# Slots placed right behind the choice, shared halves of 384 and 320 columns, and GpSimd's low parts in halves, in a decoder layer's expert stage

## The chip, the cores and the metric

One core of one Trainium2 chip runs the whole program. The metric is the device time of one execution in microseconds; of several executions the median is taken. TensorE does matrix products, VectorE (DVE) and ScalarE (ACT) elementwise work, GpSimd (POOL) elementwise work and indirect transfers, and SyncE (SP) issues most transfers.

## The reference

A decoder layer on 2048 tokens of 512 channels: attention with quantised weights, a long convolution against a context, and a mixture of experts, each followed by an addition and a layer norm. The change lies in the last:

```python
gates = softmax(xf @ router_w.T)                 # 8 experts
topv, topi = top_k(gates, 2)                     # two experts of each token, their gates renormalised
# each expert: silu(xf @ wg) * (xf @ wu) @ wd, with 352 hidden columns
routed = sum over experts of y * g[:, None]
shared = silu(xf @ sg) * (xf @ su) @ sd          # 704 hidden columns, every token
out = layernorm(x + routed + shared)
```

## The kernel before

Precision is float32. Each matrix operand is split into a high part, rounded for TensorE (`wh`, `xh`, `hh`, float32r), and a low part, the difference (`wl`, `xl`, `hl`); a product is three matmuls: high by high, low by high and high by low. ScalarE makes the high parts, VectorE the low ones.

The last `nc.Block` (L1423) holds this stage. Tokens come in 8 chunks of J = 256 (two tiles of 128). A **job** is one weight set of F = 352 hidden columns on 256 rows: a gate product and an up product in three column tiles of 128, 128 and 96 (`FT`, tile f), 24 matmuls a tile (`gate_and_up`, L2238), then silu and product (`gated`, `hidden`: `sil`, `hr`, `hh`, `hl`, L1711 to L1973), then a down product of 18 matmuls (`down`, L2271). TensorE does the gate and up part of a job and then the down part of the job before it.

The shared expert's 704 columns are two such sets of 352 (u = 0 and 1), so each chunk is two jobs. The order of the work is written out by hand for each engine:

1. Chunk 0's two jobs (j0, j1), between the layer norm before this stage and the router's logits of all chunks. In each of six steps f TensorE does one column tile, turns the next chunk's tokens (L2157), computes a chunk's logits (`logits`, L2189) and turns them back (`turn_logits`, L2198). VectorE adds the convolution (L1825), makes the statistics (`variance`, L1831 to L1837) and the scales (`scales2`, L1843 to L1847), and the low parts of the tokens (L1962) and of the hidden tiles (L1973). GpSimd takes the first guess of the reciprocal root (`rstd_guess`, L1621) and makes the low parts of the two shared weight sets, each matrix in one go (`low_part`, L1615), the down matrix in two instructions.
2. `choose` (L1854 to L1879) on VectorE, when the logits of the last chunk, 7, are turned: softmax, two largest, `both` and the gate factors. Chunk 7's logits stand behind the down product of j0, and their turn behind the first column tile of the next job.
3. Jobs j2 to j7: chunks 6, 7 and 1. `prefix` (L2204) on TensorE counts the pairs ahead of each token, behind job j2. `place` (L1882 to L1950) on VectorE follows j2's hidden tiles and turns the counts into the slot of each pair (`slot_i`) and the expert of each routed job (`exp_i`).
4. When `slot_i` is there, GpSimd scatters the token rows to DRAM (`xg`, 32 indirect transfers, L1641). When all have landed, SP loads the rows of the first routed jobs (`xrow`, L1561), and TensorE turns the first of them inside j7, behind its first column tile (`turn_slots`, L2165).
5. 23 routed jobs; each loads the weights of its expert to the staging tiles `stg`, ScalarE and VectorE split them (L1679, L1955).
6. Chunks 2 to 5 through the shared expert, two jobs each, beside the gathers of the routed results (L1650), sums and the last layer norm.

SP, GpSimd and the others each take their own list in order; a wait holds all that stands behind it on that engine. Before the change, these lines set the order of the last chunk on TensorE:

```python
turn_chunk(7); logits(6); turn_logits(5)
down(j0); logits(7); turn_logits(6)
passes(job, after={2: prefix})       # inside j2, behind its tile 0: turn_logits(7)
```

Of the kernel before, what the change touches and what calls it, by code (L numbers as in the profile page):

```python
# [9 lines left out]
F32 = mybir.dt.float32  # L10
# [14 lines left out]
def build(nc, A):  # L25
# [36 lines left out]
    with ExitStack() as ctx:  # L62
# [986 lines left out]
        top = nc.sbuf_usable_end // 32 * 32 - 4 * (2 * KC * F + NF * C + C + P)  # L1049
# [26 lines left out]
        with nc.Block() as block:  # L1076
            @block.sync
            def _(sp):
# [21 lines left out]
                sp.dma_start(stg[0][:], A["sg"][:, 0:F].rearrange("(k p) f -> p k f", p=P)).then_inc(s_stg[0], 16)  # L1100
                sp.dma_start(stg[1][:], A["su"][:, 0:F].rearrange("(k p) f -> p k f", p=P)).then_inc(s_stg[1], 16)
                full = F // P
                sp.dma_start(stg[2][:, 0:full, :], A["sd"][0:full * P, :].rearrange("(k p) c -> p k c", p=P)).then_inc(s_stg[2], 16)
                sp.dma_start(stg[2][0:F - full * P, full, :], A["sd"][full * P:F, :]).then_inc(s_stg[2], 16)
# [205 lines left out]
        slots = sb("slots", [P, NT, E])  # L1310
        before_t = sb("before_t", [P, NT, E])
# [40 lines left out]
        le = sb("le", [P, RJOBS, E])  # L1352
# [3 lines left out]
        slot_f = sb("slot_f", [P, 2, NT])  # L1356
        slot_i = sb("slot_i", [P, 2, NT], I32)
        gate = sb("gate", [P, 2, NT])
# [64 lines left out]
        with nc.Block() as block:  # L1423
# [18 lines left out]
            class Job:  # L1442

                def __init__(self, kind, c, n, e, u, wset, wp, x, xe, xn, turns, own_d, next_gu, after=None):
# [6 lines left out]
                    self.x, self.xe, self.xn = x, xe, xn  # L1451

# [23 lines left out]
            def passes(job, after):  # L1476

                prev = job_first(1)
                for i in range(2, FIRST_R):
                    j = job_first(i)  # L1480
                    job(j, prev)
                    if i in after:
                        after[i]()
                    prev = j
                job(job_r(0), prev)
                job(job_r(1), job_r(0))
# [19 lines left out]
            def split_rows(i):  # L1506

                if i < 2:
                    return [(slice(0, P), slice(0, KC))]
                return [(slice(0, P), slice(0, F // P)), (slice(0, F % P), slice(F // P, NF))]  # L1510
# [14 lines left out]
            def _(sp):  # L1525
                def gate_up(n, wg, wu):

                    for i, w in enumerate((wg, wu)):
                        sp.wait_ge(wlo_gu, 2 * (n - 1) + i + 1)
                        sp.dma_start(stg[i][:], w.rearrange("(k p) f -> p k f", p=P)).then_inc(s_stg[i], 16)  # L1530

                def down_weights(n, wd):
                    sp.wait_ge(wlo_d, n)
                    full = F // P
                    sp.dma_start(stg[2][:, 0:full, :], wd[0:full * P, :].rearrange("(k p) c -> p k c", p=P)).then_inc(s_stg[2], 16)
                    sp.dma_start(stg[2][0:F - full * P, full, :], wd[full * P:F, :]).then_inc(s_stg[2], 16)
# [15 lines left out]
                def shared_gate_up(n, u):  # L1552
                    gate_up(n, A["sg"][:, u * F:(u + 1) * F], A["su"][:, u * F:(u + 1) * F])

                def shared_down(n, u):
                    down_weights(n, A["sd"][u * F:(u + 1) * F, :])
# [53 lines left out]
            def _(pool):  # L1610

                def low_part(n, i):
                    pool.wait_ge(whi_gu if i < 2 else whi_d, 2 * n + i + 1 if i < 2 else n + 1)
                    for r, k in split_rows(i):
                        ins = nc.gpsimd.tensor_tensor(wl[n][i][r, k, :], stg[i][r, k, :], wh[n][i][r, k, :].bitcast(F32), ALU.subtract)  # L1615
                    ins.then_inc(wlo_gu if i < 2 else wlo_d, 1)
# [18 lines left out]
                pool.wait_ge(yT_ps, NT)  # L1635
                low_part(1, 2)
# [30 lines left out]
            def _(act):  # L1667
# [7 lines left out]
                def high_part(n, e, i):  # L1675

                    act.wait_ge(s_stg[i], (16 if i < 2 else 32) * (n + 1))
                    for r, k in split_rows(i):
                        ins = nc.scalar.activation(wh[e][i][r, k, :], stg[i][r, k, :], ACT.Copy)  # L1679
# [28 lines left out]
                def gated(j, f):  # L1708
                    w = FT[f][1]
                    act.wait_ge(gu_ps, NF * j.n + f + 1)  # L1710
                    nc.scalar.activation(sil[0:w, f, :], psum[0:w, f, 0:J], ACT.Silu).then_inc(sil_ready, 1)  # L1711
# [68 lines left out]
                passes(job, after={})  # L1780
# [11 lines left out]
            def _(dve):  # L1792
# [57 lines left out]
                def choose():  # L1850
# [23 lines left out]

                    link(tt(tot, top, top2, ALU.add))
# [76 lines left out]
                def low_part(n, e, i):  # L1952
                    dve.wait_ge(whi_gu if i < 2 else whi_d, 2 * n + i + 1 if i < 2 else n + 1)
                    for r, k in split_rows(i):
                        ins = tt(wl[e][i][r, k, :], stg[i][r, k, :], wh[e][i][r, k, :].bitcast(F32), ALU.subtract)  # L1955
# [10 lines left out]
                def hidden(j, f):  # L1966
                    w = FT[f][1]
# [3 lines left out]
                    tt(hr[0:w, f, :], sil[0:w, f, :], psum[0:w, f, J:2 * J], ALU.mult).then_inc(hr_ready, 1)  # L1971
                    dve.wait_ge(hh_ready, NF * j.n + f + 1)
                    tt(hl[j.e][0:w, f, :], hr[0:w, f, :], hh[j.e][0:w, f, :].bitcast(F32), ALU.subtract).then_inc(hl_ready, 1)  # L1973
# [154 lines left out]
                passes(job, after={2: place})  # L2128
# [5 lines left out]
            def _(pe):  # L2134
# [90 lines left out]
                def gate_and_up(j, f):  # L2225
                    f0, w = FT[f]
# [4 lines left out]
                    if not (isinstance(j.n, int) and j.n == 0):  # L2231
                        pe.wait_ge(hr_ready, NF * j.n + f + 1 - NF)
                    for i in range(2):
                        if f == 0:
                            pe.wait_ge(wlo_gu, 2 * j.wset + i + 1)
                        for k in range(KC):
                            for ww, xx in ((wh, xh), (wh, xl), (wl, xh)):
                                ins = mm(psum[0:w, f, i * J:(i + 1) * J], ww[j.wp][i][:, k, f0:f0 + w], xx[j.xe][:, k, :],  # L2238
# [107 lines left out]
```

## Time and profile before

| | us |
|---|---|
| median of three runs | 1049.16 |
| lowest and highest | 1047.33, 1050.04 |
| the profiled execution | 1053.57 |
| its span, first to last instruction | 1051.80 |
| TensorE busy (mean granted clock 0.953) | 941.8 (90%) |
| VectorE, ScalarE, GpSimd busy | 759.4, 471.5, 343.5 |

The profiled execution is one of its own, so its time stands beside the runs' median. Starts are us from the first instruction. Shares of busy time are averages over stages with different limits; what a stage is bound by is read from that stage. "PE" is TensorE's matmuls, "PEld" its weight loads, which overlap them; "x18" counts instructions; names stand as out<-in. The clock is given as a share of full speed.

### The profile page before, as it was taken

To read this page: it belongs to the slowest core of one execution; us is meant where nothing else is said; L and a number is where in the kernel's file an instruction comes from. 1 tells how busy PE (TensorE), PEld (TensorE's weight loads), DVE (VectorE), ACT (ScalarE), POOL (GpSimd) and SP (SyncE) were. 2 spreads that over 40 slices of the span, in tenths; PEclk is the share of its full clock that TensorE was granted. 3 is DMA by queue.
4 is the path that set the end of the run, shared out by engine and by line. 5 is a ranking of instruction groups with operands and counts; after the bars stand their busy time and mean duration, and the time that the engine had idled before them with its cause. 6 is when DMAs were issued, how large, how long until landed. Compare 5 with 4: busy or idle time off the path is not lost.

```text
span 1051.8 us, 18640 instructions
## 1 busy us (share of the span) xinstructions
PE 941.8 (90%) x6444; PEld 813.4 (77%) x6460; DVE 759.4 (72%) x1521; ACT 471.5 (45%) x748; POOL 343.5 (33%) x565
## 2 busy tenths in 40 slices
PE   2779998888767999999589989999999999999995
PEld 2557776667646777777577989999999999999993
DVE  7658888887745699999896642667677676765766
ACT  5457657666443100000444222466666665662332
POOL 2344334454342577776431065000000000005332
PEclk9979999999877999999699999999999999999997
DMA  8443245543201233335200075487888878755333
GB/s 322 101 101 73 61 114 141 141 96 98 51 1 45 89 115 128 111 129 171 60 28 1 1 253 200 149 263 252 266 273 281 263 252 283 241 156 152 122 122 119
DMA packets 80593, 153.16 MB, mean 146 GB/s; under 512 B 7592, under 2 KB 35368, under 8 KB 80528
## 3 DMA queue, kind: packets, MB, share of 16 engines
q1 hardware_dynamic: 73104, 129.23, 39.8%
q0 software_dynamic: 7424, 23.08, 7.4%
q8 instruction: 40, 0.66, 0.3%
q14 instruction: 25, 0.20, 0.1%
HBM read 98.06 MB, written 33.11 MB: 125 GB/s over the span
## 4 chain that ended last, share of the span: by engine, by line
PE 37%; DVE 8%; POOL 3%; issue 2%; ACT 1%; DMA 1%; DVEq 0%
PE psum L2238 19%; PE psum L2271 12%; POOL xg L1641 3%; PE psum L2249 3%; PE psum L2165 2%; DVE hl L1973 1%; DVE stats L1831 1%; PE psum L2157 1%; DVE xs L1825 1%; DVE xl L1962 1%; DVE n L1843 0%; PE psum L2189 0%; DVE hr L1971 0%; DVE got L2022 0%; ACT hh L1715 0%
## 5 line engine op out<-in xcount | busy, mean ns | idle before, releaser
L1273 PE MATMUL psum<-kv,toep 128*128 128x288 f32 x640 | 155.4, 406 | 0.8 <-ACT cT L1171 0.8
L1273 PEld LDWEIGHTS psum<-kv,toep 128*128 128x128 f32 x640 | 121.5, 190 | 34.5 <-ACT cT L1171 1.0
L1650 POOL DMA_INDIRECT got<-yg,slot_i x32 | 32.3, 1011 | 344.1 <-DMA yg<-yout 302.4
L2238 PE MATMUL psum<-xh,wh_g 128*128 128x256 f32 (+1 forms) x384 | 111.7, 291 | 3.5 <-issue 3.5
L1715 ACT ACTIVATE hh<-hr 128x256 fp32r<-128x256 f32 (+1 forms) x96 | 40.1, 418 | 166.4 <-DVE hr L1971 166.4
L2238 PE MATMUL psum<-xl,wh_u 128*128 128x256 f32 (+1 forms) x384 | 108.9, 284 | 0.0
L2238 PE MATMUL psum<-xl,wh_g 128*128 128x256 f32 (+1 forms) x384 | 108.7, 283 | 0.0
L2238 PE MATMUL psum<-xh,wh_u 128*128 128x256 f32 (+1 forms) x384 | 108.6, 283 | 0.0
L2238 PE MATMUL psum<-xh,wl_u 128*128 128x256 f32 (+1 forms) x384 | 108.4, 282 | 0.0
L2238 PE MATMUL psum<-xh,wl_g 128*128 128x256 f32 (+1 forms) x384 | 108.2, 282 | 0.0
L635 DVE TENSOR_REDUCE cx<-psum 128x3 f32<-128x384 f32 x128 | 67.2, 554 | 39.5 <-PE psum L855 26.4
L2271 PE MATMUL psum<-wh_d,hh 128*128 128x512 f32 (+1 forms) x213 | 85.1, 399 | 4.6 <-DVE hl L1973 4.6
L2271 PE MATMUL psum<-wh_d,hl 128*128 128x512 f32 (+1 forms) x213 | 84.7, 397 | 0.0
L2271 PE MATMUL psum<-wl_d,hh 128*128 128x512 f32 (+1 forms) x213 | 83.9, 394 | 0.0
L1973 DVE TENSOR_TENSOR hl<-hr,hh 128x256 fp32r<-128x256 f32 (+1 forms) x96 | 48.8, 508 | 47.5 <-ACT hh L1715 47.5
L2238 PEld LDWEIGHTS psum<-xh,wh_g 128*128 128x128 f32 (+1 forms) x384 | 69.6, 181 | 5.2 <-issue 4.3
L1178 ACT ACTIVATE kv<-cT 128x256 f32 (+1 forms) x32 | 13.2, 416 | 134.5 <-PE psum L1273 134.5
L2238 PEld LDWEIGHTS psum<-xl,wh_g 128*128 128x128 f32 (+1 forms) x384 | 69.7, 182 | 0.8
L2238 PEld LDWEIGHTS psum<-xh,wl_u 128*128 128x128 f32 (+1 forms) x384 | 70.1, 182 | 0.0
L2238 PEld LDWEIGHTS psum<-xh,wl_g 128*128 128x128 f32 (+1 forms) x384 | 69.9, 182 | 0.0
L2238 PEld LDWEIGHTS psum<-xh,wh_u 128*128 128x128 f32 (+1 forms) x384 | 69.8, 182 | 0.0
L2238 PEld LDWEIGHTS psum<-xl,wh_u 128*128 128x128 f32 (+1 forms) x384 | 69.6, 181 | 0.0
(318 smaller groups left out, 2502.5 us busy)
## 6 DMA issues: line engine op xcount, KB each, us to landing
stg_g<-in_wg SPq DMA_DIRECT2D x23, 704.0 KB, 5.5
stg_u<-in_wu SPq DMA_DIRECT2D x23, 704.0 KB, 5.6
stg_d<-in_wd SPq DMA_DIRECT2D x23, 512.0 KB, 4.0
xg<-zero SPq DMA_DIRECT2D x32, 312.0 KB, 3.7
toep<-krow SPq DMA_DIRECT2D x32, 256.0 KB, 3.4
xrow<-xg SPq DMA_DIRECT2D x16, 512.0 KB, 5.0
yg<-yout SPq DMA_DIRECT2D x16, 512.0 KB, 5.5
qst<-hi SPq DMA_DIRECT2D x48, 128.0 KB, 3.3
```

Source lines behind the costliest of these rows:

```text
L635: ins = nc.vector.tensor_reduce(cx[:, :, h], psum[:, 7 - h % 2, 0:N + P].rearrange("p (a n) -> p a n", n=P), X, ALU.max)
L1178: nc.scalar.activation(kv[e][:, :, DIAG:PAIRN], a[:, :, ds(I * h, I)], ACT.Square).then_inc(kv_sq, 1)
L1273: ins = mm(psum[:, 4 * e + lb, :].rearrange("p (b n) -> p b n", n=YROW)[:, :, 0:PAIRN], toep[e][:, d], kv[e][:, mb * B:(mb + 1) * B, :], s ...
L1641: nc.gpsimd.indirect_dma_start(out=xg_rows, out_offset=bass.IndirectOffsetOnAxis(slot_i[:, w, t:t + 1], 0), in_=xs[:, t, :], in_offset=Non ...
L1650: nc.gpsimd.indirect_dma_start(out=got[i % 2][:, t, w, :], out_offset=None, in_=yg_rows, in_offset=bass.IndirectOffsetOnAxis(slot_i[:, w, ...
L1715: nc.scalar.activation(hh[j.e][0:w, f, :], hr[0:w, f, :], ACT.Copy).then_inc(hh_ready, 1)
L1825: tt(xs[:, u, :], xs[:, u, :], conv_out_bank(u), ALU.add).then_inc(res2, 1)
L1973: tt(hl[j.e][0:w, f, :], hr[0:w, f, :], hh[j.e][0:w, f, :].bitcast(F32), ALU.subtract).then_inc(hl_ready, 1)
L2165: ins = nc.tensor.transpose(psum[:, TR + t, k * P:(k + 1) * P], xrow[r.e][:, t, k * P:(k + 1) * P], ident[:])
L2238: ins = mm(psum[0:w, f, i * J:(i + 1) * J], ww[j.wp][i][:, k, f0:f0 + w], xx[j.xe][:, k, :], start=(k == 0 and ww is wh and xx is xh), sto ...
L2249: ins = mm(psum[:, i, 0:F], xx[j.xe][:, k, 0:P], ww[j.wp][i][:, k, :], start=(k == 0 and ww is wh and xx is xh), stop=(k == KC - 1 and ww ...
L2271: ins = mm(psum[:, DN + t, :], aa[j.e][0:w, f, t * P:(t + 1) * P], ww[j.wp][2][0:w, f, :], start=(f == 0 and aa is hh and ww is wh and (al ...
```

## The change

It does five things. The shared 704 columns are cut into 384 and 320 in place of 352 and 352. In the 320 set the third tile holds 64 up columns and 64 gate columns at once: one matmul serves both, and in its down product the low part of the hidden rows lies under the high part, on partitions 64 to 127, against a second copy of the same weight rows. The weights of gate and up lie in one SBUF tile, and the staging tiles are 384 wide for all sets. GpSimd makes each low part in two halves, each behind a stated point of VectorE's work. Chunk 7's logits come before j0's down product, their turn behind its first six matmuls; `prefix` stands inside j2 behind its tile 0, `place` right behind `choose`, and the gate factors behind `place`. Cut to its core:

```diff
+        HALF = [NF * P, 2 * F - NF * P]
+        MIX = HALF[1] - (NF - 1) * P
-        stg = [sb("stg_g", [P, KC, F]), sb("stg_u", [P, KC, F]), sb("stg_d", [P, NF, C])]
+        stg = [sb("stg_g", [P, KC, HALF[0]]), sb("stg_u", [P, KC, HALF[0]]), sb("stg_d", [P, NF, C])]
...
-            wh.append([sb(f"wh_g{i}", [P, KC, F], F32R), sb(f"wh_u{i}", [P, KC, F], F32R), sb(f"wh_d{i}", [P, NF, C], F32R)])
-            wl.append([sb(f"wl_g{i}", [P, KC, F], F32R), sb(f"wl_u{i}", [P, KC, F], F32R), sb(f"wl_d{i}", [P, NF, C], F32R)])
+            room = max(HALF[i], F)
+            for parts, name in ((wh, "wh"), (wl, "wl")):
+                ug = sb(f"{name}_ug{i}", [P, KC, 2 * room], F32R)
+                parts.append([ug[:, :, room:2 * room], ug[:, :, 0:room], sb(f"{name}_d{i}", [P, NF, C], F32R), ug, ug[:, :, HALF[1]:2 * HALF[1]]])
...
+            def set_width(n):
+                if not isinstance(n, int) or 1 < n < LAST_SET:
+                    return F
+                return HALF[n % 2]
...
-                        sp.dma_start(stg[i][:], w.rearrange("(k p) f -> p k f", p=P)).then_inc(s_stg[i], 16)
+                        if i == 0 and w.shape[1] == HALF[1]:
+                            sp.dma_start(stg[i][:, :, 0:MIX], columns[:, :, HALF[1] - MIX:HALF[1]]).then_inc(s_stg[i], 16)
+                            sp.dma_start(stg[i][:, :, MIX:HALF[1]], columns[:, :, 0:HALF[1] - MIX]).then_inc(s_stg[i], 16)
+                        else:
+                            sp.dma_start(stg[i][:, :, 0:w.shape[1]], columns).then_inc(s_stg[i], 16)
...
-                    sp.dma_start(stg[2][0:F - full * P, full, :], wd[full * P:F, :]).then_inc(s_stg[2], 16)
+                    for at in range(0, 2 * rest if rest == MIX else rest, rest):
+                        sp.dma_start(stg[2][at:at + rest, full, :], wd[full * P:full * P + rest, :]).then_inc(s_stg[2], 16)
...
-                low_part(0, 0)
+                low_half(0, 0, 0)
+                low_half(0, 0, 1)
                 rstd_guess(0)
-                low_part(0, 1)
+                behind_scales(0, 0, 1, 0)
                 rstd_guess(1)
+                behind_scales(1, 0, 1, 1)
                 rstd_guess(2)
-                low_part(0, 2)
+                behind_scales(2, 0, 2, 0)
                 rstd_guess(3)
-                low_part(1, 0)
+                behind_hidden(0, 0, 2, 1)
+                behind_scales(3, 1, 0, 0)
                 rstd_guess(4)
-                low_part(1, 1)
-                for g in range(5, NA):
-                    rstd_guess(g)
+                behind_hidden(1, 1, 0, 1)
+                behind_scales(4, 1, 1, 0)
+                rstd_guess(5)
+                behind_hidden(2, 1, 1, 1)
+                rstd_guess(6)
+                rstd_guess(7)
                 pool.wait_ge(yT_ps, NT)
-                low_part(1, 2)
+                behind_hidden(4, 1, 2, 0)
+                behind_hidden(5, 1, 2, 1)
...
+                def gate_factors():
                     link(tt(tot, top, top2, ALU.add))
...
                 choose()
-                passes(job, after={2: place})
+                place()
+                gate_factors()
+                passes(job)
...
+                    up_at, low = (0, hh[j.e][w:2 * w, f, :]) if j.mixed and f == NF - 1 else (J, hl[j.e][0:w, f, :])
+                    tt(hr[0:w, f, :], sil[0:w, f, :], psum[0:w, f, up_at:up_at + J], ALU.mult).then_inc(hr_ready, 1)
...
+                    if j.mixed and f == NF - 1:
+                        for k in range(KC):
+                            for ww, xx in ((wh, xh), (wh, xl), (wl, xh)):
+                                ins = mm(psum[:, f, 0:J], ww[j.wp][3][:, k, f0:f0 + P], xx[j.xe][:, k, :],
+                                         start=(k == 0 and ww is wh and xx is xh), stop=(k == KC - 1 and ww is wl))
+                        ins.then_inc(gu_ps, 1)
+                        return
...
+                        three = ((hh, wh, w), (hl, wh, w), (hh, wl, w))
+                        if j.mixed and f == NF - 1:
+                            three = ((hh, wh, 2 * w), (hh, wl, w))
...
+                        if after_first and (f, t) == (0, tiles - 1):
+                            after_first()
...
                         if f == 0 and isinstance(j.n, int) and j.n == 2:
-                            turn_logits(NA - 1)
+                            prefix()
...
-                down(j0)
                 logits(7)
                 turn_logits(6)
-                passes(job, after={2: prefix})
+                down(j0, after_first=lambda: turn_logits(7))
+                passes(job)
```

A new `low_half(n, i, half)` waits for ScalarE's high part, subtracts two of the four row blocks (for the down matrix two and then one) and signals the low part after the second; `behind_scales(g, ...)` first waits for the scales of chunk g, `behind_hidden(f, ...)` for hidden tile f of j0 and j1.

## Rows read from the trace of the kernel before

**Rows 1.** Windows: us, busy PE, PEld, DVE, ACT, POOL; PEclk, DMA share, GB/s.
```profile
548.70:561.30 12.60, 12.60 (x107) 11.38 (x104) 10.31 (x29) 8.08 (x14) 1.30 (x2) 1.00 0.00 1
...
611.10:614.50 3.40, 3.40 (x18) 3.40 (x17) 1.20 (x4) 1.10 (x3) 2.49 (x4) 0.51 0.83 208
...
653.50:1019.40 365.90, 365.46 (x2578) 344.35 (x2579) 247.13 (x377) 204.64 (x316) 31.96 (x33) 1.00 0.70 222
```

**Rows 2.** Chain of waits, 604 to 665: start us, us, what.
```profile
607.71 1.13 POOL xg L1641
...
609.15 0.98 POOL xg L1641
...
647.53 2.72 DMA xg<-xs,slot_i
...
655.03 5.68 PE psum L2238 x48
...
660.71 4.13 PE psum L2271 x18
```

**Rows 3.** Timeline of TensorE: start us, us, instruction [idle before it <- releaser].
```profile
609.99 0.35 PE L2238 MATMUL psum<-xh,wh_g 128*128 128x256 f32 x1 [2.71 <-issue]
...
653.93 1.09 PE L2165 MATMUL psum<-ident,xrow 128*128 128x128 f32 x8 [0.48 <-DMA xrow<-xg]
...
1038.30 0.80 PE L2271 MATMUL psum<-wh_d,hh 96*128 96x512 f32 x1 [3.17 <-DVE hl L1973]
```

**Rows 4.** Groups by shape, VectorE, 505 to 570: count, busy us, mean ns, idle before.
```profile
L1973 DVE TENSOR_TENSOR hl<-hr,hh 128x256 fp32r<-128x256 f32 x4 | 9.8, 2452 | 1.9 <-ACT hh L1715 1.9
...
L1843 DVE TENSOR_TENSOR n<-g 128x2 f32<-128x2 f32 x8 | 5.8, 721 | 0.0
...
L1844 DVE TENSOR_TENSOR n<-n,ve 128x2 f32<-128x2 f32 x8 | 2.3, 291 | 0.3
...
L1846 DVE TENSOR_TENSOR rstd<-n,g 128x2 f32<-128x2 f32 x8 | 1.3, 161 | 0.3
```

**Rows 5.** Timeline of VectorE and GpSimd around 540 and 549.
```profile
540.11 3.22 POOL L1615 TENSOR_TENSOR wl_u<-stg_u,wh_u 128x1408 fp32r<-128x1408 f32 x1
...
540.18 3.42 DVE L1973 TENSOR_TENSOR hl<-hr,hh 128x256 fp32r<-128x256 f32 x1 [0.48 <-ACT hh L1715]
...
549.34 0.42 DVE L1973 TENSOR_TENSOR hl<-hr,hh 96x256 fp32r<-96x256 f32 x1 [0.49 <-ACT hh L1715]
```

**Rows 6.** Groups by shape, GpSimd, 505 to 600.
```profile
L1615 POOL TENSOR_TENSOR wl_d<-stg_d,wh_d 128x1024 fp32r<-128x1024 f32 x2 | 4.8, 2395 | 0.0
...
L1615 POOL TENSOR_TENSOR wl_d<-stg_d,wh_d 96x512 fp32r<-96x512 f32 x2 | 2.8, 1382 | 0.0
```

**Rows 7.** Chain of waits, 574 to 584.
```profile
574.34 4.33 PE psum L2271 x18
...
578.67 1.37 PE psum L2189 x12
...
580.04 0.54 PE psum L2198 x4
...
580.57 3.05 PE psum L2238 x24
```

**Rows 8.** Timeline of VectorE, 573 to 608.
```profile
573.49 1.29 DVE L1962 TENSOR_TENSOR xl<-psum,xh 128x512 fp32r<-128x512 f32 x2 [2.41 <-ACT xh L1684]
...
584.20 0.29 DVE L1854 TENSOR_REDUCE t<-psum 128x16 f32<-128x128 f32 x1 [9.42 <-PE psum L2198]
...
589.68 0.29 DVE L1873 TENSOR_TENSOR both<-one,one 128x128 f32<-128x128 f32 x1
...
590.68 0.17 DVE L1879 TENSOR_TENSOR gate<-t,t 128x16 f32<-128x16 f32 x1
...
596.10 2.91 DVE L1891 TENSOR_TENSOR before_t<-before_t,psum 128x8 f32<-128x8 f32 x15
...
607.23 0.18 DVE L1936 CAST slot_i<-slot_f 128x32 int32<-128x32 f32 x1
```

More of the change, by code:

```diff
@@ L1309, in build @@
         both = sb("both", [P, NT, E])
-        slots = sb("slots", [P, NT, E])
-        before_t = sb("before_t", [P, NT, E])
+        slots, before_t = ex, lg
+        le = sb("le", [P, RJOBS, E])
+        slot_f = sb("slot_f", [P, 2, NT])
+        gate = sb("gate", [P, 2, NT])
         upto = sb("upto", [P, E, E])
@@ L1451, in __init__, with tile @@
                     self.x, self.xe, self.xn = x, xe, xn
+                    self.width = F if kind == "r" else HALF[wp]
+                    self.mixed = kind == "m" and wp == 1
+                def tile(self, f):
+                    return f * P, min(P, self.width - f * P)
             def router_buffer(c):
@@ L1474, in job_after, with passes @@
                            turns=u == 1 and n < NJ - 1, own_d=i < 2, next_gu=i == 0)
-            def passes(job, after):
+            def passes(job):
                 prev = job_first(1)
@@ L1504, in row_wise, with loads, weights, split_parts @@
                 return buffer[:].rearrange("p f j -> p (f j)")[:, 0:F]
-            def split_rows(i):
+            def set_width(n):
+                if not isinstance(n, int) or 1 < n < LAST_SET:
+                    return F
+                return HALF[n % 2]
+            def loads(n, i):
+                one = 32 if i == 2 else 16
+                if i == 1:
+                    return one * (n + 1)
+                if not isinstance(n, int):
+                    return one * (n + 1) + 16
+                return one * (n + 1) + 16 * (n > 0) + 16 * (n >= LAST_SET)
+            def weights(parts, e, width, i):
+                return parts[e][4 if i == 0 and width == HALF[1] else i]
+            def split_parts(n, i):
+                w = set_width(n)
                 if i < 2:
-                    return [(slice(0, P), slice(0, KC))]
-                return [(slice(0, P), slice(0, F // P)), (slice(0, F % P), slice(F // P, NF))]
+                    return [(slice(0, P), slice(0, KC), slice(0, w))]
+                if w == F:
+                    return [(slice(0, P), slice(0, F // P), slice(0, C)), (slice(0, F % P), slice(F // P, NF), slice(0, C))]
+                return [(slice(0, P), slice(0, NF), slice(0, C))]
             def acc_row(c, t):
@@ L1675, in high_part @@
                 def high_part(n, e, i):
-                    act.wait_ge(s_stg[i], (16 if i < 2 else 32) * (n + 1))
-                    for r, k in split_rows(i):
-                        ins = nc.scalar.activation(wh[e][i][r, k, :], stg[i][r, k, :], ACT.Copy)
+                    act.wait_ge(s_stg[i], loads(n, i))
+                    for r, k, q in split_parts(n, i):
+                        ins = nc.scalar.activation(weights(wh, e, set_width(n), i)[r, k, q], stg[i][r, k, q], ACT.Copy)
                     ins.then_inc(whi_gu if i < 2 else whi_d, 1)
@@ L1708, in gated @@
                 def gated(j, f):
-                    w = FT[f][1]
+                    _, w = j.tile(f)
+                    gate_at = MIX if j.mixed and f == NF - 1 else 0
                     act.wait_ge(gu_ps, NF * j.n + f + 1)
-                    nc.scalar.activation(sil[0:w, f, :], psum[0:w, f, 0:J], ACT.Silu).then_inc(sil_ready, 1)
+                    nc.scalar.activation(sil[0:w, f, :], psum[gate_at:gate_at + w, f, 0:J], ACT.Silu).then_inc(sil_ready, 1)
                     act.wait_ge(hr_ready, NF * j.n + f + 1)
@@ L1779, in _ @@
                 exponentials()
-                passes(job, after={})
+                passes(job)
                 rounds(act, job)
@@ L1966, in hidden @@
                 def hidden(j, f):
-                    w = FT[f][1]
+                    _, w = j.tile(f)
                     dve.wait_ge(sil_ready, NF * j.n + f + 1)
@@ L2225, in gate_and_up @@
                 def gate_and_up(j, f):
-                    f0, w = FT[f]
+                    f0, w = j.tile(f)
                     if f == 0:
@@ L2237, in gate_and_up @@
                             for ww, xx in ((wh, xh), (wh, xl), (wl, xh)):
-                                ins = mm(psum[0:w, f, i * J:(i + 1) * J], ww[j.wp][i][:, k, f0:f0 + w], xx[j.xe][:, k, :],
+                                at = f0 + MIX if j.mixed and i == 0 else f0
+                                ins = mm(psum[0:w, f, i * J:(i + 1) * J], weights(ww, j.wp, j.width, i)[:, k, at:at + w], xx[j.xe][:, k, :],
                                          start=(k == 0 and ww is wh and xx is xh), stop=(k == KC - 1 and ww is wl))
@@ L2267, in down @@
                     for f, t in order:
-                        f0, w = FT[f]
+                        _, w = j.tile(f)
                         pe.wait_ge(hl_ready, NF * j.n + f + 1)
-                        for aa, ww in ((hh, wh), (hl, wh), (hh, wl)):
-                            ins = mm(psum[:, DN + t, :], aa[j.e][0:w, f, t * P:(t + 1) * P], ww[j.wp][2][0:w, f, :],
+                        three = ((hh, wh, w), (hl, wh, w), (hh, wl, w))
+                        if j.mixed and f == NF - 1:
+                            three = ((hh, wh, 2 * w), (hh, wl, w))
+                        for aa, ww, rows in three:
+                            ins = mm(psum[:, DN + t, :], aa[j.e][0:rows, f, t * P:(t + 1) * P], ww[j.wp][2][0:rows, f, :],
                                      start=(f == 0 and aa is hh and ww is wh and (alone or j.u == 0)),
```

55 lines of the change are left out of this document (32 added, 23 removed).

## The prediction

> **What bounds the kernel now.** I read the windows first. From 653.50 to 1019.40 us TensorE is busy 365.46 of 365.90 us at full clock, VectorE 68% and ScalarE 56% [rows 1]: there only fewer matmuls help. So I asked what sets the 653.50, with the chain of waits [rows 2]: GpSimd issues 32 scatters of token rows, the first at 607.71 and the last at 647.53; 2.72 later the rows are in DRAM, the first routed rows are loaded, and at 653.93 TensorE turns them. The reader is to see that this chain starts with the slots and moves only if they do. TensorE has its own work meanwhile and comes to the turn at 653.45, 0.48 us early [rows 3], so it too must get there sooner.
>
> The first chunk's stretch (505 to 574) is VectorE's. Its groups show means far above the unhindered time [rows 4]: four 128-row hl cost 2.45 us each against 0.42 for the 96-row one at 549.34 [rows 5]; eight first steps of the variance chain 0.72 against 0.16 for a later one of the same shape, eight second steps 0.29. The surplus is 4 x 2.03 + 8 x 0.56 + 8 x 0.13 = 8.1 + 4.5 + 1.0 = 13.6 us. The timeline tells why [rows 5]: an hl that starts 0.07 us after GpSimd's low part ends 0.27 us behind it. VectorE waits out GpSimd's whole instruction.
>
> **The change part by part.**
>
> *Low parts in halves.* GpSimd's forms take 2.40 us for 1024 elements and 1.38 for 512 [rows 6]: 0.37 us fixed and 1.98 ns per element (so 3.16 for 1408, where [rows 5] has 3.22). The new halves have 768 (1.89 us), 640 (1.64), 1024 and 512 elements. Each starts behind the scales or behind an hl. VectorE then has two bn_stats and two aggregates (1.6 us), or xl and the residual add (2.5 us), which read PSUM or have one SBUF input and are not among the stretched groups. What stays of the 13.6: the first two halves run back to back and end 0.7 us later than the one before; the 1024-element halves outlast their cover twice (0.9 and 0.75); the rest 0.2. That is 2.5, so 11.1 us go. Not all of it comes through: in two unhindered turns TensorE is busy 12.60 of 12.60 us [rows 1], so the two engines are nearly level, and low part u of set 1 now comes behind the third hidden tile, late for TensorE by an estimated 1 to 2 us. I take **9.8 us**. Bounds: 5 (TensorE or ScalarE is late next) and 11.1.
>
> Queues: SP's load of the second up half waits for a low part that now ends later; the 320-column gate half is two loads and the last down rows are two, one issue more each. I cost these at nothing, as ScalarE comes to the new weights only chunks later; were that cover gone, ScalarE and with it TensorE would wait, inside the lower bound.
>
> *Logits ahead.* Chunk 7's logits stood behind 18 down matmuls (4.33 us) and its turn behind 24 more (3.05) [rows 7]; the choice began at 584.20, while its xl had ended at 574.78 [rows 8]. New, on the old clock: 574.85, logits 1.4, turn of chunk 6 0.54, six down matmuls 1.4, turn 0.54, so 578.8: **5.4 us**. The six cover ScalarE's copy of the logits.
>
> *Slots behind the choice.* From the choice's start to both took 5.77 us; VectorE then did the gates, three hidden tiles and the sum into acc before place began at 596.10; slot_i ended at 607.41 [rows 8]: 23.2 us. New: between the last turn and prefix TensorE has 12 down matmuls (2.8) and the first part of the next pass (3.05) [rows 7], 5.8 against 5.8, so it waits about nothing; prefix 0.6, a little over a turn's 0.54; place 11.3. That is 17.7: **5.5 us**. Behind prefix stands the rest of that pass, not delayed. Behind place on VectorE stand the gates (five small operations, 0.9 from 589.97 to 590.85 [rows 8]) and the hidden tiles, for which TensorE waits: it went on at 609.99 after 2.71 idle [rows 3], 13.9 after place began. New it can go on 14.8 after place begins but arrives 5.7 + 3.7 = 9.4 after (48 matmuls and a short down, below), so its stall grows from 2.7 to 5.4. That costs nothing while the scatters are later still: TensorE then needs 43.5 us to the turn (609.99 to 653.45), less 3.8 by the mixed tiles, so is there 54.5 after place begins; the scatter chain needs 11.3 + 46.5 (607.41 to 653.93) = 57.8. The cover is **3.3 us**, and this is the new wait.
>
> The gates now run beside the first scatters. The old first scatter, beside place's last operations, took 1.13 us against 0.98 for the second [rows 2]. Bounds 0 and the whole 0.9; I take **0.2 lost**, near those rows. The Trainium skill (SBUF — State Buffer, Who interferes with whom) says that a VectorE instruction in a two-port mode locks GpSimd out, so that its DMA descriptors starve; by it the loss would be nearer the upper bound, and the sum up to 0.7 lower. The trace fits it in part: an early scatter is longer, by 0.15 us.
>
> *TensorE waits 3.3 us at the turn.* After the 2.71 us idle the clock was soon granted at 0.51 (1.2 of 2.4 GHz) for 3.40 us [rows 1, 3], which lost about half of it. The old turn, after 0.48 idle, had no such loss. I take **1.5 lost**; bounds 0 and 3.
>
> *Mixed tiles.* 48 gate and up matmuls take 5.68 us, 18 down 4.13 [rows 2]: 0.118 and 0.229 each. Width 384 instead of 352 costs nothing: three tiles as before. The 320 half needs 12 fewer gate and up matmuls (1.42) and 2 fewer down (0.46) per chunk. Of eight chunks, chunk 0 lies in the first stretch, 6 and 7 before the turn (the 3.8 above: they only lengthen the wait). Behind the turn lie chunk 1's last part, **1.9**, and four late chunks: 4 x 1.42 + 3 x 0.46 = 7.1. The fourth down falls away, because at the end TensorE waits 3.17 us for VectorE's hl [rows 3]. I take **6.9**, as VectorE may hold a first late tile; bounds 5 and 7.1. Silu of partitions 64 to 127 into 0 to 63, and the low part written into 64 up, are not in the trace; between nothing and double an hl's 0.42 they lie in VectorE's idle third [rows 1].
>
> *Staging 384 wide, gate and up in one tile.* The routed weights now have gaps between rows. Costed at nothing: as many elements, in pieces of the same 352 columns; the price otherwise is the third rival's.
>
> Sum: 9.8 + 5.4 + 5.5 - 0.2 - 1.5 + 1.9 + 6.9 = **27.8 us**. The profiled execution took 1053.57 (span 1051.80 and 1.77 around it) and would take 1025.8. It lies 4.4 above the runs' median of 1049.16, to which I apply the same gain: **1021.4**.
>
> **The rivals.**
> 1. *The lock stays:* halves block VectorE as long in total, only elsewhere. For it: two halves have twice the fixed 0.37, so a pair is longer than the whole. Against: bn_stats and PSUM operands are not stretched beside GpSimd. The first term falls away: gain 18.0, 1031.
> 2. *TensorE sets the turn:* should issue or place be 3.3 us shorter, the wait and its slow clock go: gain 27.8 + 3.3 + 1.5 = 32.6, 1016.6. Against: the scatters' issue is even, 39.8 us from the first to the last.
> 3. *Slower, by the pitch:* with gaps in the weight tiles, VectorE's low parts of 23 routed jobs take longer. It decides once VectorE's idle 32% is used up, 4.2 us of the some 13 that a job's 72 and 18 matmuls take; to eat 27.8 us and 3.2 more needs 31/23 = 1.35 beyond that, 5.6 us more in each job. At 5.6 the time is 1021.4 + 23 x 1.4 = 1053.6. For it: no such form is in the profile. Against: as many elements and columns as before.
> 4. *It doesn't do what it says:* the earlier slots are undone by a TensorE that reaches the turn late, its stall doubled. Then only the mixed tiles count, 1.9 + 6.9 less the 1.5: 1042. Under 0.3% is left only if these fail too.
>
> **How the numbers follow.** Forecast 0.74, lock 0.12, TensorE at the turn 0.06, pitch 0.03, the fourth 0.05 (0.03 of it at 1042, 0.02 within the noise). The forecast's bounds reach from 27.8 - 4.8 - 0.7 - 1.5 - 1.9 = 18.9 to 27.8 + 1.3 + 0.2 + 1.5 + 0.2 = 31.0 gained, 1030.3 to 1018.2; with the first two rivals the range is 1016 to 1031.5. A change of 0.3%, 3 us, is about what a measurement here can tell. Faster 0.95, same 0.02, slower 0.03.
>
> **What would show it.** Right: no hl above 0.5 us; the choice about 15 us earlier (569) and the slots about 21 (587), the first scatter with them; TensorE idle some 5 us before the second half's pass and 3 at the turn of the routed rows (633), the clock low after each; the late chunks 1.9 us shorter. Wrong: long hl or scales at other places, no wait at the turn, low parts of the routed jobs much longer than now, with TensorE waiting in the rounds.

## The result and the profile after

The changed kernel takes **1037.3 us** (median of 4, 1034.82 to 1039.55) where the kernel before, run beside it, takes 1049.6: a ratio of 0.988, 95% interval 0.984 to 0.991, so 12.3 us less. The forecast was 27.8 less, 1021.4, with a range up to 1031.5. The time fell, but by less than half of that.

The profiled executions took 1053.57 before and 1035.89 after. Of these 17.7 us, 4.6 lie ahead of the expert stage: TensorE's first turn of that stage starts at 505.87 before and at 501.27 after. In the executions below, whose attention and convolution ahead of it are the same, it starts anywhere from 499.00 to 509.09. So where two traces are compared, times count from that turn ("the stage's start"):

| us | slots done | turn of the routed rows | from there to the span's end |
|---|---|---|---|
| before | 101.54 | 148.06 | 397.87 |
| after | 80.76 | 138.41 | 394.32 |
| gained | 20.8 | 9.65 | 3.55 |
| predicted gain | 20.7 | 20.5 | 7.3 (8.8 less 1.5 of clock) |

The slots came as early as forecast. The turn that was to follow them came less than half as much earlier as forecast. The chain of waits of the changed kernel shows why (start, duration, what; PE is TensorE):

```profile
563.49 0.55 PE psum L2256 x4
...
564.07 0.30 DVE t L1907
...
569.56 0.30 DVE both L1926
569.86 0.04 issue
569.90 0.49 PE psum L2262 x2
570.39 0.22 PE psum L2263 x2
570.62 5.75 PE psum L2304 x48
576.37 4.25 PE psum L2340 x16
580.63 4.97 issue
585.60 7.51 PE psum L2304 x48
593.11 1.44 PE psum L2294 x12
594.55 4.11 PE psum L2340 x18
598.66 8.63 PE psum L2304 x72
607.29 4.25 PE psum L2340 x16
611.55 3.06 PE psum L2304 x24
...
639.85 0.87 PE psum L2223 x8
```

From 569.90 to the turn the chain is TensorE's alone, with one hole of 4.97. GpSimd's scatters, through which the chain before went [rows 2], are not in it. The hole stands before the pass of job j3, the *first* pass behind the one (j2's) in which the placing begins. The kernel before had its hole of 2.71 [rows 3] one pass and one down product later, before j4's. Here are the start of the placing, the slots, the first two scatters, the load of the first routed rows and their turn in the timelines:

```profile
570.73 2.91 DVE L1945 TENSOR_TENSOR lg<-lg,psum 128x8 f32<-128x8 f32 x15 [0.69 <-PE psum L2263]
...
581.85 0.18 DVE L1990 CAST slot_i<-slot_f 128x32 int32<-128x32 f32 x1
...
582.33 1.13 POOL L1693 DMA_INDIRECT xg<-xs,slot_i  x1 [26.83 <-DVE slot_i L1990]
583.76 0.98 POOL L1693 DMA_INDIRECT xg<-xs,slot_i  x1 [0.31 <-issue]
...
584.87 0.17 DVE L1933 TENSOR_TENSOR gate<-t,t 128x16 f32<-128x16 f32 x1
585.08 0.42 DVE L2027 TENSOR_TENSOR hr<-sil,psum 128x256 f32<-128x256 f32 x1
...
624.45 0.90 SPq L1595 DMA_DIRECT2D xrow<-xg  x2
...
639.68 0.49 PE L2223 MATMUL psum<-ident,xrow 128*128 128x128 f32 x3
```

The rows' load is issued at 624.45. TensorE turns them 15.2 us later and waits for nothing there. What ends its hole is VectorE's first hidden tile at 585.08, behind the slots, the experts and the gates.

The wait for the low parts is gone, as forecast. In the stretch to 565, VectorE's groups by shape are (count, busy us, mean ns, idle before):

```profile
L1890 DVE TENSOR_SCALAR ve<-mv 128x2 f32<-128x2 f32 x8 | 3.4, 428 | 0.3
L2029 DVE TENSOR_TENSOR hl<-hr,hh 128x256 fp32r<-128x256 f32 x5 | 2.1, 425 | 2.4 <-ACT hh L1768 2.4
L1896 DVE TENSOR_TENSOR n<-g 128x2 f32<-128x2 f32 x8 | 1.9, 235 | 0.0
L1897 DVE TENSOR_TENSOR n<-n,ve 128x2 f32<-128x2 f32 x8 | 1.3, 161 | 0.3
```

The hl that took 2452 ns takes 425, n falls from 721 and 291 to 235 and 161 [rows 4]. Only ve grew, from a mean of 231 to 428: three of the eight (0.41, 0.99 and 1.19 us) run into the end of a half. That is 1.6 us, with 0.7 in one n: 2.3 of the 2.5 that were to stay. ve has a single input, mv in SBUF, so the prediction's reason for its cover (VectorE operations that "read PSUM or have one SBUF input" are not stretched) does not hold for every such operation.

A mixed down product has 16 matmuls where there were 18, and is *longer*: 4.25 against 4.11 in the chain above. TensorE's timeline around 579 shows where:

```profile
578.50 0.39 PE L2340 MATMUL psum<-wh_d,hl 128*128 128x512 f32 x1
578.73 0.39 PE L2340 MATMUL psum<-wl_d,hh 128*128 128x512 f32 x1
578.96 0.39 PE L2340 MATMUL psum<-wh_d,hh 128*128 128x512 f32 x1
579.27 0.50 PE L2340 MATMUL psum<-wl_d,hh 64*128 64x512 f32 x1
579.71 0.49 PE L2340 MATMUL psum<-wh_d,hh 128*128 128x512 f32 x1
580.13 0.50 PE L2340 MATMUL psum<-wl_d,hh 64*128 64x512 f32 x1
```

Matmuls of 128 rows start 0.23 us apart. Into and out of one of 64 rows it is 0.31, 0.44 and 0.42.

At the end, ScalarE finishes a late chunk's rows ahead of the third silu, which VectorE waits for. TensorE waits for a hidden tile that VectorE makes 16 us later (timelines of ScalarE, VectorE and TensorE):

```profile
998.29 1.50 ACT L1757 ACTIVATE xs<-xs,shift,rstd 128x512 f32<-128x512 f32 x2
999.82 0.38 ACT L1764 ACTIVATE sil<-psum 64x256 f32<-64x256 f32 x1
...
1000.23 0.41 DVE L2027 TENSOR_TENSOR hr<-sil,psum 64x256 f32<-64x256 f32 x1 [1.39 <-ACT sil L1764]
...
1016.33 0.80 PE L2340 MATMUL psum<-wh_d,hh 128*128 128x512 f32 x1 [2.41 <-DVE hl L2029]
```

### The profile page after: what moved, and what is told of

It is laid out like the page before. It is cut to its first block, busy times and chain, and to the rows that moved or that the text cites. A ratio compares the mean times of both kernels' runs of the same rounds, so it can differ in the third digit from the quotient of the medians.

```text
span 1034.0 us, 18443 instructions
## 1 busy us (share of the span) xinstructions
PE 929.8 (90%) x6348; PEld 795.4 (77%) x6348; DVE 748.0 (72%) x1519; ACT 471.3 (46%) x744; POOL 344.1 (33%) x569
## 4 chain that ended last, share of the span: by engine, by line
PE 35%; DVE 10%; ACT 3%; issue 2%; DMA 1%; POOL 0%; SPq 0%; DVEq 0%; ACTq 0%
PE psum L2304 18%; PE psum L2340 11%; PE psum L2315 3%; PE psum L2223 2%; DVE hr L2027 1%; DVE xs L2083 1%; DVE got L2078 1%; DVE xl L2017 1%; ACT xh L1736 1%; DVE stats L1884 1%; DVE xs L1878 1%; ACT hh L1768 1%; ACT xs L1757 1%; DMA yg<-yout 1%; DVE stats L2092 1%
## 5 line engine op out<-in xcount | busy, mean ns | idle before, releaser
L2304 PE MATMUL psum<-xh,wh_ug 128*128 128x256 f32 (+1 forms) x704 | 202.9, 288 | 7.0 <-issue 5.9
L2304 PE MATMUL psum<-xh,wl_ug 128*128 128x256 f32 (+1 forms) x704 | 199.3, 283 | 0.0
L2304 PE MATMUL psum<-xl,wh_ug 128*128 128x256 f32 (+1 forms) x704 | 199.2, 283 | 0.0
L2304 PEld LDWEIGHTS psum<-xh,wh_ug 128*128 128x128 f32 (+1 forms) x704 | 131.5, 187 | 10.2 <-issue 8.3
L2304 PEld LDWEIGHTS psum<-xl,wh_ug 128*128 128x128 f32 (+1 forms) x704 | 131.6, 187 | 0.6
L2304 PEld LDWEIGHTS psum<-xh,wl_ug 128*128 128x128 f32 (+1 forms) x704 | 131.4, 187 | 0.0
L1768 ACT ACTIVATE hh<-hr 128x256 fp32r<-128x256 f32 (+2 forms) x96 | 40.1, 418 | 168.3 <-DVE hr L2027 168.3
L1181 ACT ACTIVATE kv<-cT 128x256 f32 (+1 forms) x32 | 13.2, 416 | 134.5 <-PE psum L1276 134.5
L2009 DVE TENSOR_TENSOR wl_d<-stg_d,wh_d 128x1024 fp32r<-128x1024 f32 (+2 forms) x48 | 45.4, 986 | 27.8 <-ACT wh_d L1731 27.8
L480 ACT ACTIVATE pt<-psum 128x768 f32<-128x768 f32 x64 | 50.7, 805 | 19.3 <-PE psum L899 19.1
L915 PE MATMUL psum<-pt,vx 128*64 128x256 f32 x256 | 44.3, 422 | 14.5 <-POOL pt L368 12.6
```

The lines of the kernel that those rows point to most:

```text
L480: nc.scalar.activation(pt[:, n % PT], psum[:, s:s + 2, 0:N + P], ACT.Exp, scale=SCALE).then_inc(exp_done, 1)
L915: mm(psum[r, 4, 0:N], vx[e][:, 0, at:at + VPAD], pt[:, n % PT, x, 0:N], start=True, stop=False, skip_group_check=True)
L1768: nc.scalar.activation(hh[j.e][0:w, f, :], hr[0:w, f, :], ACT.Copy).then_inc(hh_ready, 1)
L2009: ins = tt(weights(wl, e, set_width(n), i)[r, k, q], stg[i][r, k, q], weights(wh, e, set_width(n), i)[r, k, q].bitcast(F32), ALU.subtract)
L2304: ins = mm(psum[0:w, f, i * J:(i + 1) * J], weights(ww, j.wp, j.width, i)[:, k, at:at + w], xx[j.xe][:, k, :], start=(k == 0 and ww is wh ...
```

## The experiments

The theory formed on these traces: **TensorE's own work, not the scatters, sets the turn**, so the new hole is on the path; and the 64-row matmul gives away what the mixed down was to save. All ratios are against the kernel before on the same chip, with 95% intervals. The last three columns count as in the table above. The changed kernel's own ratio is 0.988 (0.984 to 0.991). The medians come from several chips, on which the kernel before took 1049.6 to 1051.03, so where a run is set against the changed kernel the differences of the medians are loose by some microseconds, and the traces decide.

| run | median us | ratio | slots | turn | to the end |
|---|---|---|---|---|---|
| halves alone | 1037.69 | 0.988 (0.984 to 0.992) | 90.72 | 137.22 | 397.84 |
| order alone | 1055.88 | 1.006 (1.003 to 1.009) | 91.23 | 150.72 | 396.97 |
| hidden tile first | 1032.11 | 0.983 (0.979 to 0.986) | 81.96 | 132.05 | 394.26 |
| low matmul on 128 rows | 1036.54 | 0.989 (0.984 to 0.993) | 80.63 | 137.16 | 393.28 |
| low matmul on 96 rows | 1035.55 | 0.986 (0.983 to 0.988) | 80.60 | 137.02 | 393.26 |
| old order | 1036.89 | 0.986 (0.983 to 0.990) | 90.86 | 137.45 | 392.75 |
| both mends | 1028.64 | 0.976 (0.973 to 0.980) | 82.60 | 131.13 | 393.03 |
| both, later finish | 1026.24 | 0.977 (0.974 to 0.980) | 81.88 | 130.40 | 390.02 |
| the same again | 1024.8 | 0.975 (0.972 to 0.978) | 81.69 | 130.20 | 390.21 |
| later finish alone | 1036.81 | 0.986 (0.983 to 0.988) | 81.85 | 139.40 | 392.06 |
| old order, mended | 1036.55 | 0.987 (0.983 to 0.990) | 90.76 | 137.09 | 389.64 |

**Halves alone.** On the kernel before:

```diff
-    low_part(0, 1)
+    behind_scales(0, 0, 1, 0)
...
+    behind_scales(1, 0, 1, 1)
```

> The kernel before with GpSimd's low parts in halves, and nothing else of the change. Both theories: the choice starts about 10 us earlier than in the kernel before, and TensorE's own way and the scatters move with it together, so the time falls by 8 to 11 us, to 1039 to 1042. If VectorE's lock stays in another place (the prediction's first rival): under 3 us, over 1046.

Measured: 12.3 us less (8 to 17), of which the traces place 10.84 at the turn and none behind it. The first term, 9.8 with bounds 5 and 11.1, is right (the halves have 704 elements here, 768 and 640 in the changed kernel). Here the scatters do set the turn; the chain of waits of this run, its last scatter, the landing and the load:

```profile
632.86 0.96 POOL xg L1658
634.12 2.85 DMA xg<-xs,slot_i
636.99 3.53 DMA xrow<-xg
640.56 1.09 PE psum L2182 x8
```

In the medians this one part of the change gives the whole of its gain. In the traces the change gains 9.65 + 3.55 = 13.2 and this part 10.8, which leaves some 2.4 for all the other parts.

**Order alone.** On the kernel before, with `prefix` inside j2 behind its tile 0 as in the change:

```diff
-    passes(job, after={2: place})
+    place()
+    gate_factors()
+    passes(job, after={})
...
-    down(j0)
     logits(7)
     turn_logits(6)
-    passes(job, after={2: prefix})
+    down(j0, after_first=lambda: turn_logits(7))
+    passes(job, after={})
```

> The kernel before with the order alone changed: chunk 7's logits ahead of the first down product, and the slots placed right behind the choice. The prediction's account (the scatters set the turn of the routed rows, TensorE has 3.3 us to spare there): slots 10 to 11 us earlier, 0.2 and 1.5 us lost beside them, so 9 us gained, about 1040. New theory (TensorE's own work sets the turn, because the stall now stands one whole pass and a down product earlier than I had counted): slots 10 to 11 us earlier all the same, but the turn moves by under 2 us to either side, since the stall of some 5 us and the slow clock behind it take the place of the old stall of 2.7 and the wait of 0.5: 1047 to 1052, no clear change.

Measured: slower, by 3 to 9 us. The slots come 10.3 us earlier (101.54 to 91.23; 10.9 forecast), and the turn comes 2.7 us *later*. Its timeline has a hole of 5.18 and no wait at the turn:

```profile
599.32 0.55 PE L2241 MATMUL psum<-xh,wh_g 128*128 128x256 f32 x1 [5.18 <-issue]
...
655.23 1.03 PE L2168 MATMUL psum<-ident,xrow 128*128 128x128 f32 x8
```

Earlier slots buy nothing by themselves, and the hole costs what it grew by: 5.18 less 2.71 is 2.5 of the 2.7. The median lies above the 1047 to 1052 that I had expected; the trace accounts for 1.8 us in all (2.7 less 0.9 behind the turn), and the rest stays open.

**The hidden tile first.** On the changed kernel, VectorE:

```diff
     choose()
+    hidden(job_first(2), 0)
     place()
-    gate_factors()
     passes(job)
```

The loop over that job's (j2's) tiles leaves the first one out. The experts of the routed jobs and the gate factors follow its tiles and the sum into acc.

> The changed kernel with the first hidden tile of the second half's job ahead of the slots on VectorE, and the experts' part of the placing and the gate factors behind that job's tiles. New theory (TensorE sets the turn, and its stall for that tile is on the path): the stall of 4.97 us shrinks to under 1 and the slow clock behind it, 1.7 us, goes; slots about 1.4 us later, still ahead of TensorE; 4.5 to 6.5 us less than the changed kernel's 1037.3, so 1031 to 1033. The prediction's account (the scatters set the turn): slots 1.4 us later make it 1.4 us slower, about 1038.7.

Measured: 5.2 us less than the changed kernel in the medians. The hole is gone, and with it the slow matmuls behind it; this run's chain:

```profile
578.52 5.75 PE psum L2310 x48
584.26 4.25 PE psum L2346 x16
588.52 6.06 PE psum L2310 x48
594.58 1.44 PE psum L2300 x12
```

4.97 + (7.51 - 6.06) = 6.4, and the turn is 6.36 earlier, though the slots are 1.2 later. That separates the two accounts: by the prediction's this kernel would have been slower.

**The old order again**, on the changed kernel (the diff of the order, undone):

> The changed kernel with the old order: down product ahead of chunk 7's logits, gate factors behind the choice, three hidden tiles and acc ahead of the slots. Left of the change are the halves of the low parts and the mixed tiles. New theory (the new order's stall of 5 us is on the path and the earlier slots are not): the turn of the routed rows comes about 137.2 us after the stage's start, set by the scatters as in the run with halves alone, against 138.4 in the changed kernel, and the late chunks are as short as there, so 1 to 2 us less than the changed kernel's 1037.3: 1035 to 1037. The prediction's account (the order is worth 5.4 + 5.5 less 1.7): 9 us more, 1046.

Measured: 1036.89 against 1037.3, no difference; the turn is 0.96 earlier and waits 0.36 us for the rows. In the changed kernel the new order, meant to be worth 10.7, is worth nothing. Behind the turn this run is 1.6 us shorter (392.75 against 394.32), though nothing there was changed: TensorE's first wait at the end is 1.16 and not 2.41. Why stays open, and a single trace places an effect on that stretch only to about this much.

**The low matmul on 128 and on 96 rows.** On the changed kernel:

```diff
-    three = ((hh, wh, 2 * w), (hh, wl, w))
+    three = ((hh, wh, 2 * w), (hh, wl, 2 * w))
```

(`w + 32` for 96.)

> The changed kernel with the second matmul of a mixed last down tile on 128 rows and not 64 (it adds the product of the two low parts, which the changed kernel leaves out). New theory (a matmul of 64 rows between those of 128 is not overlapped with its neighbours: 0.43 us from one to the next where 0.229 is usual): 16 matmuls of a mixed down take about 3.66 us and not 4.25, and the 24 behind them 2.86 and not 3.06; 0.8 us in each of the eight chunks, of which five to seven lie on the path: 4 to 5.5 us less than 1037.3, so 1032 to 1033.5. Rival (the 16 matmuls are slow for another reason, such as VectorE's hidden tile coming late): no change, 1037.

> The changed kernel with the second matmul of a mixed last down tile on 96 rows and not 64. If the slow pitch of the mixed down belongs to the 64 rows alone: its 16 matmuls take 3.66 us as with 128 rows, 1036.5 as that run. If any change from 128 to fewer rows and back costs it: 4.25 us as in the changed kernel, 1037.3. The 18 matmuls of a narrow down, which change from 128 to 96 rows once per tile, speak for the first.

In the medians both are within the noise of the changed kernel. The traces tell them apart from it. The chains of waits on 128 rows and on 96:

```profile
574.11 3.65 PE psum L2340 x16
577.77 5.89 issue
...
577.96 3.68 PE psum L2340 x16
581.64 5.56 issue
```

So 64 rows cost 0.6 us in a down, and 0.2 more in the 24 matmuls behind one (3.06 against 2.87); 96 rows cost nothing. As expected of the duration, not of the time: ahead of the turn the 0.6 before the hole is given back at once, as the hole grows from 4.97 to 5.89 and 5.56, and at the end TensorE's first wait grows from 2.41 to 4.67. Only 1.2 us at the turn and 1.0 behind it come through, where I had expected 4 to 5.5 in all.

**Both mends together.** The hidden tile first and the low matmul on 128 rows, on the changed kernel.

> The changed kernel with the hidden tile ahead of the slots and the mixed down on 128 rows. New theory: no stall behind the second chunk's down any more, so the 0.6 us of each of the two mixed downs ahead of the turn of the routed rows come through (with the hidden tile ahead alone the turn is 132.05 us after the stage's start, so here 130.5 to 131), and 1 us behind it as with the 128 rows alone: 2 to 2.5 us less than the 1032.1 with the hidden tile ahead, 1029.5 to 1030. If the scatters set the turn as soon as TensorE comes 1 us earlier: 131 to 132, and 1031.

Measured: 8.7 less than the changed kernel, 3.5 less than with the hidden tile alone (2 to 2.5 expected). The turn, at 131.13, is 0.9 earlier. A little of the hole is left, for j2's second hidden tile, which VectorE still makes behind the slots (timeline of TensorE):

```profile
587.02 0.39 PE L2310 MATMUL psum<-xh,wh_ug 128*128 128x256 f32 x1 [0.63 <-DVE hr L2028]
```

For these 0.63 us the slots set the turn again, by way of this tile and not of the scatters: here and in the two runs with the later finish the turn comes 48.5 us behind them (131.13 less 82.60).

**The later finish**, with both mends, alone, and with the old order. ScalarE:

```diff
-    if f == 1 and isinstance(j.n, int) and j.n > FIRST_X + 2:
+    if f == 2 and isinstance(j.n, int) and j.n > FIRST_X + 2:
```

> The kernel with both mends, and ScalarE's finish of a late chunk's rows (1.5 us) behind the third silu of a late job and not behind the second. Theory (in the changed kernel VectorE's hidden tiles for the last product wait 1.4 us for the silu behind those rows, and the 128-row down gives its time to the same wait, 4.67 where it was 2.41): TensorE's first wait at the end falls from some 4.7 to 3.2 us, 1 to 1.5 us less than with both mends. Rival (the gathered rows come late to VectorE in the late jobs, which waits 6 us for them, and the silu is not what it waits for): no change.

> The changed kernel with ScalarE's finish of a late chunk's rows behind the third silu and not behind the second, and nothing else. Theory (the third hidden tile of the last product waits 1.4 us for a silu that stands behind those rows): the stretch from the turn of the routed rows to the end falls from 394.3 to about 393, TensorE's first wait at the end from 2.41 to about 1: 1 to 1.5 us less than 1037.3. If the time goes to the second wait at the end, which has the DVE's hidden tile behind it too: under 0.5 us.

> The kernel with the hidden tile ahead of the slots, the mixed down on 128 rows and the later finish, once more beside the other two: turn 130 to 131 us after the stage's start, 390 us behind it, 1024 to 1028; and beside the 1028.64 of the kernel without the later finish 1 to 3 us less.

With both mends, TensorE's first wait at the end falls from 4.64 to 1.84 and 1.85, the second rises from 2.49 to 3.16 and 3.17, and the stretch behind the turn falls from 393.03 to 390.02 and, the second time, 390.21. The timeline of the second time:

```profile
1002.51 0.50 PE L2346 MATMUL psum<-wh_d,hh 128*128 128x512 f32 x1 [1.85 <-DVE hl L2030]
...
1006.64 0.80 PE L2346 MATMUL psum<-wh_d,hh 128*128 128x512 f32 x1 [3.17 <-DVE hl L2030]
```

The medians, 1026.24 and 1024.8 against 1028.64, point the same way, but their intervals overlap. Alone on the changed kernel the stretch falls by 2.3, the first wait from 2.41 to 1.04 and the median by 0.5. The old order without it had a wait of 1.16, so alone its effect is not shown; with both mends it is.

> Halves and mixed tiles with the old order, the mixed down on 128 rows and the finish of the rows behind the third silu. Theory (the scatters set the turn of the routed rows in the old order, TensorE in the new one): turn about 137.3 us after the stage's start whatever TensorE saves ahead of it, the rest about 390 as with both mends and the later finish: some 390 + 137.3 against 390 + 130.4, so 6 to 7 us more than the mended kernel with the new order, 1033. If the new order is worth nothing even when its stall is gone: the same time as that kernel, 1026 to 1027.

Measured: 1036.55 against 1024.8 on the same chip. TensorE now waits 1.58 for the rows:

```profile
639.36 0.88 PE L2224 MATMUL psum<-ident,xrow 128*128 128x128 f32 x6 [1.58 <-DMA xrow<-xg]
```

The stretch behind the turn is the same (389.64); the turn is 6.9 us later (137.09 against 130.20). With its hole mended the new order is worth those 6.9. The medians differ by 11.7, more than that; the single executions of either spread over 9 to 11 us, so I take the 6.9.

## Why the prediction was wrong

**Halves: right.** 9.8 forecast, 10.8 at the turn in the run with halves alone. The Trainium skill says (SBUF — State Buffer, Who interferes with whom) that the engine which issues first keeps the shared port pair for its whole instruction, and that a VectorE instruction with two SBUF inputs contends with GpSimd's reads. The trace agrees: hl waited out a whole low part before, and takes 425 ns where no half runs. Rival 1 falls.

**Logits ahead and slots behind the choice: right as times, wrong as gains.** The choice starts 15.5 us earlier (15.2 forecast), the slots are done 20.8 earlier (20.7). The first scatter takes 1.13 and the second 0.98, as before: the gates cost the scatters nothing that shows. From the first scatter to the load it is 42.1 us (582.33 to 624.45), and 42.5 before (607.71 to 650.25, [rows 2]). So neither the 0.2 nor the upper bound of 0.9 came.

**The step that failed is the cover of 3.3 us**: "TensorE then needs 43.5 us to the turn (609.99 to 653.45), less 3.8 by the mixed tiles, so is there 54.5 after place begins". I counted from where TensorE went on in the kernel before. But place moved ahead of a whole job, so TensorE's hole moved with it, to before a pass that in the old trace lies *ahead* of the hole. That pass and the down behind it, 5.75 + 1.44 + 4.11 = 11.3 us, now have to be done after the hole and were not in my 43.5. The mixed tiles saved 1.4 less 0.3 less 0.4 = 0.7 instead of 3.8: one of the two mixed passes is j3's, counted in the 11.3 already, and the two mixed downs and the 24 matmuls behind each got longer. 43.5 + 11.3 - 0.7 is 54.1; measured, from 585.60 to 639.85, 54.25. TensorE went on 14.9 after place began (585.60 less 570.73; 14.8 forecast), so it reached the turn 69.1 after, not 54.5. The scatters' chain, forecast at 57.8, was right: the load is issued 53.7 after place began (624.45 less 570.73), and one takes 3.53 in the run with halves alone, so 57.2. TensorE was not 3.3 early but 11.9 late. The turn came 69.1 after place began and not 58.0 (57.8 and the 0.2), and these 11 us are what is missing at the turn, 20.5 less 9.65.

With that the hole was no longer free, as the run with the hidden tile first shows: without the hole the turn is 6.36 us earlier, behind later slots. I had its size (5.4; 4.97 measured) and its place on VectorE (behind place and the gates), and costed it at nothing by a cover that wasn't there. Rival 4 named this mechanism, "a TensorE that reaches the turn late, its stall doubled", at 0.05. It went wrong on its price: it left the halves out, which move TensorE and the slots alike, and so came to 1042.

**The clock at the turn: no such loss**, as there was no wait. It fell behind the new hole instead. Windows of the changed kernel (us, busy PE, PEld, DVE, ACT, POOL; granted clock, DMA share, GB/s), behind the hole and ahead of it:

```profile
585.95:589.60 3.65, 3.65 (x21) 3.65 (x21) 2.66 (x7) 1.37 (x4) 2.74 (x4) 0.57 0.82 230
589.60:593.11 3.51, 3.51 (x32) 3.51 (x31) 1.32 (x3) 0.80 (x2) 2.60 (x4) 1.00 1.02 371
570.62:576.37 5.75, 5.75 (x49) 5.75 (x49) 4.71 (x29) 0.00 (x0) 0.00 (x0) 1.00 0.02 4
```

For 3.65 us the granted clock was 0.57, near the lower of its two levels (1.2 of 2.4 GHz), then 1.00, the upper. 48 matmuls took 7.51 us behind the hole against 5.75 ahead of it: 1.8 us, on the path.

**Mixed tiles: the gate and up right, the down wrong.** 12 matmuls for 24, 1.44 us for 2.85, as forecast. Of the 8.8 behind the turn 3.55 came. The 0.46 per down became a loss of some 0.3 (0.1 in the down, 0.2 behind it), and in the last job the finish of the rows held the silu. TensorE comes to its first wait at the end 378.78 us behind the turn in the kernel before, 374.24 in the changed one and 371.26 on 128 rows, so 4.5 and 7.5 of the 8.8 are saved in its own work; on 128 rows what follows, with the longer wait, gives 2.9 of that back. With 128 rows and the later finish 7.7 to 7.9 come (397.87 less 390.21 and 390.02). So the term itself was off by about 1 of 8.8; of that last 1 I can only say that with the mends TensorE once stands 0.80 us in the late jobs, and that VectorE waits for gathered rows in them (6.09 us at 940 in the run on 128 rows). That VectorE may hold a late tile was in my bounds; the 64 rows were not.

The Trainium skill has the rule that spoke against this part (TensorEngine Tiling (Array Packing), Tiling Modes and Key Properties): 64 rows is another row tiling than 128, and changing the mode drains TensorE. It gives no price. The trace agrees, and gives one: 0.08 to 0.21 us at each change. 96 rows, which is no tiling of its own there, costs nothing, in the kernel before as in the run on 96. The prediction priced the two matmuls fewer at the usual 0.229 and had no row with an operand of 64 rows.

**Pitch: as said.** With gaps in the weight tiles a low part of 1408 elements takes 1623 ns in the rounds, as before. Rival 3 falls, and rival 2, which had TensorE set the turn because the scatters came early, stood on the wrong side: TensorE set it because it came late.

## What to carry to other kernels

When a step moves ahead of other work, the engine that waits for it does that work *after* the wait: recount both arrivals from the step's new place, work by work, instead of carrying a stretch over from the old trace. An earlier producer is worth only what its consumer's own queue leaves, and a hole is free only as long as the other arrival is later, so put the one tile that the consumer needs ahead of the long step. Before an operand's shape is halved, look for its form in the trace; fewer matmuls of a form that isn't there may be no shorter.

## What the runs showed of the hardware that I had not expected

A matmul on 64 of the 128 rows between matmuls on 128 starts 0.31 to 0.44 us behind its neighbour, where 0.23 is usual at the same 512 columns; on 96 rows it starts at the usual distance. Using the full rows, with more products in one matmul, was the faster form: 3.65 against 4.25 us for the 16.

The best version here, 1024.8 to 1026.24 us, has the changed kernel's order with one hidden tile ahead of the slots, the mixed down on 128 rows and the finish of the rows behind the third silu: 2.5% less than the kernel before (ratio 0.975, 0.972 to 0.978) and 11 to 12.5 us less than the changed one.
